# Second layer norm: who adds the seventh residual unit, and where the first inverse roots stand

### What does this kernel compute?

```python
x = x + xattn(_layernorm(x), ctx_1024, ctx_1024, Wq, bq, Wk, bk, Wv, bv, Wo, bo)   # x: 1 x 2048 x 256
x = x + ffn(_layernorm(x), W_in, b_in, W_out, b_out)

def _layernorm(x, axis=-1, eps=1e-05):
    m = jnp.mean(x, axis=axis, keepdims=True)
    v = jnp.var(x, axis=axis, keepdims=True)
    return (x - m) / jnp.sqrt(v + eps)

def ffn(x, W_in, b_in, W_out, b_out):
    x_sim = quantize_a16(x)           # one scale from max |x| over all of x
    hidden = gelu(x_sim @ quantize_w8(W_in) + b_in)
    return quantize_a16(hidden) @ quantize_w8(W_out) + b_out
```

### What does the change do?

Unit 6 joins unit 4 in `POOL_SUMS`. On ScalarE the first square root moves ahead of the copy of the last transposed unit, and the copy of unit 6's inverse comes behind that. On VectorE the first roots come directly behind the sum of unit 5, the sum of unit 6 is gone, and the statistics of unit 7 come ahead of those of unit 6.

```diff
-        POOL_SUMS = (4,)
+        POOL_SUMS = (4, 6)
...
             taken(0)
             turned(6)
+            deviation(0)
             turned(7)
-            deviation(0)
+            taken(1)
             normalise(0)
             transposed(0, 1)
             deviation(1)
...
             link(last)
             spreads(0)
             residual(5)
+            roots(0)
             statistics(5)
-            roots(0)
             statistics(4)
-            for i in (6, 7):
-                residual(i)
-                last = statistics(i)
-            link(last)
+            residual(7)
+            statistics(7)
+            link(statistics(6))
             spreads(1)
             largest(0)
             roots(1)
```

### Where does the old version spend its time?

One profiled execution on the slowest core, in us unless ns is written; L12 is line 12 of the kernel. 1 busy time (PEld: TensorE's weight loads), 2 busy tenths in 40 slices (PEclk: granted clock), 3 DMA queues, 4 the chain that ended last, 5 costly groups with the idle time before them and its releaser, 6 DMA issues.

```text
span 157.0 us, 2852 instructions
## 1 busy us (share of the span) xinstructions
PE 148.3 (94%) x1089; PEld 108.6 (69%) x1089; DVE 119.7 (76%) x264; ACT 89.9 (57%) x134; POOL 50.4 (32%) x64
## 2 busy tenths in 40 slices
PE   7999999999999899999999968999999999999980
PEld 5997476894897678799654945344444688888870
DVE  0108878563998899834598998799998979999961
ACT  3374525740033002732955879799999859999410
POOL 8004000008793000000003654299999900000002
PEclk9999999999999999999999999999999999999999
DMA  5999999200000000000000000000000000003307
GB/s 161 281 355 400 420 417 420 87 4 0 0 4 0 0 4 0 2 0 4 0 0 2 0 0 4 0 0 0 2 0 4 0 0 0 4 0 134 134 14 257
DMA packets 4253, 12.23 MB, mean 78 GB/s; under 512 B 608, under 2 KB 1120, under 8 KB 3728
## 3 DMA queue, kind: packets, MB, share of 16 engines
q1 hardware_dynamic: 3808, 11.85, 20.4%
q10 hardware_dynamic: 432, 0.20, 0.5%
HBM read 9.95 MB, written 2.10 MB: 77 GB/s over the span
## 4 chain that ended last, share of the span: by engine, by line
PE 81%; DVE 10%; ACT 3%; issue 1%; POOLq 1%; POOL 1%; DVEq 0%; ACTq 0%
PE ps L1265 17%; PE ps L1231 9%; PE ps L1034 9%; PE ps L1225 7%; PE ps L1055 6%; PE ps L1171 5%; PE ps L1046 5%; PE ps L1000 5%; PE ps L1185 3%; PE ps L1095 2%; PE ps L990 2%; DVE sm L879 2%; DVE sm L863 2%; ACT arena L550 2%; PE ps L1180 1%
## 5 line engine op out<-in xcount | busy, mean ns | idle before, releaser
L1265 PE MATMUL ps<-woutq,arena 128*128 128x256 f16 x256 | 28.3, 273 | 0.0
L1265 PEld LDWEIGHTS ps<-woutq,arena 128*128 128x128 f16 x256 | 25.1, 98 | 3.1
L614 ACT ACTIVATE arena<-ps,colv,sm 128x1024 f32<-128x1024 f32 (+1 forms) x19 | 19.2, 1080 | 1.4 <-PE ps L1231 1.3
L956 DVE SCALAR_TENSOR_TENSOR arena<-scr,sm,arena 128x1024 f16<-128x1024 int16 x16 | 19.5, 1280 | 0.4 <-ACT scr L648 0.4
L1231 PE MATMUL ps<-arena,winq 128*128 128x512 f16 x64 | 18.2, 379 | 0.3 <-DVE arena L915 0.3
L1225 PE MATMUL ps<-arena,winq 128*128 128x512 f16 x64 | 18.2, 379 | 0.1
L640 ACT ACTIVATE scr<-arena,sm 128x1024 int16<-128x1024 f32 x15 | 16.0, 1132 | 0.0
L1055 PE MATMUL ps<-wvo,arena 128*128 128x256 f32 x64 | 15.7, 388 | 0.0
L931 DVE TENSOR_REDUCE sm<-arena 128x1 f32<-128x1024 f32 x13 | 14.9, 1204 | 0.6 <-ACT arena L614 0.6
L1034 PE MATMUL ps<-arena,wqk 128*128 128x512 f32 x32 | 14.3, 595 | 0.0
L1055 PEld LDWEIGHTS ps<-wvo,arena 128*128 128x128 f32 x64 | 11.6, 190 | 2.9 <-issue 1.6
(11 more groups left out here) (198 smaller groups left out, 270.4 us busy)
## 6 DMA issues: line engine op xcount, KB each, us to landing
arena<-x_dram SPq DMA_DIRECT2D x4, 512.0 KB, 5.4
out_dram<-arena SPq DMA_DIRECT2D x7, 256.0 KB, 2.0
arena<-ctx_in_dram SPq DMA_DIRECT2D x3, 448.0 KB, 5.8
tabs<-tabr_dram SPq DMA_DIRECT2D x1, 1328.5 KB, 11.1
arena<-winT_dram SPq DMA_DIRECT2D x1, 1024.0 KB, 13.1
arena<-wout_dram SPq DMA_DIRECT2D x1, 1024.0 KB, 15.1
arena<-turn_dram SPq DMA_DIRECT2D x1, 1024.0 KB, 17.1
arena<-ctx_in_dram SPq DMA_DIRECT2D x2, 224.0 KB, 3.2
```

What stands on the lines that cost most here:

```text
L614: a.activation(H[:, f, t0:t0 + 512 * count], ps[:, b0:b0 + count, :].rearrange("p n c -> p (n c)"), ACT.Gelu, bias=colv[:, 6 + f:7 + f], s ...
L956: v.scalar_tensor_tensor(out=low_piece(n), in0=n16[:, n % 8, :], scalar=rf[:, f:f + 1], in1=piece(Hhi, n), op0=ALU.mult, op1=ALU.subtract) ...
L1265: last = t.matmul(o[:, 256 * (k % 2):256 * (k % 2) + 256], part[:, f, t0:t0 + 128] if part is Hhi else part[:, f % 4, t0:t0 + 128], woutq[ ...
```

### What were the times without the change?

| | before |
|---|---|
| median of 3 runs | 159.43 us (158.95 to 159.57) |
| profiled execution, own time | 158.91 us |
| its span | 157.0 us |
| PE busy | 148.3 us (94%) |
| DVE busy | 119.7 us (76%) |
| ACT busy | 89.9 us (57%) |
| POOL busy | 50.4 us (32%) |
| chain that ended last, by engine | PE 81%, DVE 10%, ACT 3%, issue 1%, POOL 1% |
| PEclk, all 40 slices | 9 tenths or more of full speed |

### What was expected?

VectorE was taken to set the time where the change acts, TensorE in the feed-forward part. The removed sum's 0.71 us plus 0.05 us from the roots gave 0.76 us, 0.7 us at the end: 158.7 us, range 158.2 to 159.4 us.

### Did it help?

New time over old: 0.9955, so close to no change.

| | before | after |
|---|---|---|
| median of 20 runs | 159.63 us | 159.19 us |
| ratio of after to before, 95% interval | | 0.9955 (0.9937 to 0.9973) |
| profiled execution, own time | 158.91 us | 160.01 us |
| its span | 157.0 us | 158.2 us |
| DVE busy | 119.7 us | 118.8 us |

What follows compares the result with a forecast made beforehand.

Steps and rivals of the forecast that it cites:

- The main cause: On VectorE, which sets the time there: removing the sum of unit 6 takes off 0.71 us, from 87.12 to 87.83.
- moving the roots takes nothing away but about 0.05 us: On VectorE: the roots' move removes no work, only fills the write latency behind the sum of unit 5, some 0.05 us.
- The early square root ahead of the last turned copy: On ScalarE: aggregates end at 83.96, so the root fits before the last turned copy at 84.59; inverse 7 isn't delayed.
- GpSimd's sum of unit 6 in time for VectorE: The added 1.29 us sum ends near 87.2; VectorE wants unit 6 at about 88.4, so it doesn't wait.
- GpSimd's first normalisation just off the path: Starts 0.6 us later, ends near 89.4; TensorE reaches the last unit of these transposes near 89.6.
- The rest follows unchanged: Second roots through first low products come 0.76 us earlier; the feed-forward part, bound by TensorE, follows unchanged.
- feared worse order in the feed-forward part: GpSimd's later normalisation delays first transposes and copies; feed-forward pipeline loses the gain and more: 160.0 us; slower by over 0.5%: 0.08.
- losses on the way: From the second half's stages to the kernel's end: 0.7 us of the 0.76 us saved was expected to arrive.

### Why was the prediction right, and where a step of it failed?

The prediction was 158.7 us against 159.43 us before, 0.46% less; measured were 159.19 against 159.63 us, a ratio of 0.9955 (0.9937 to 0.9973). Direction, range and the size of the saving held. The time itself was 0.5 us too low, 0.2 us of it because the kernel before had a median of 159.43 us over the 3 runs at hand and of 159.63 us over 20. The prediction's account of what the order of the roots is for did not hold.

**The main cause.** VectorE does one sum of 128x512 less, which took 0.71 us from its start to that of the next operation, in a stretch where VectorE sets the time. From TensorE's start on inverses 6 and 7 to its transposes of the second normalised half, 9.46 us became 8.61 us, and TensorE's last long run of products also came 0.84 us earlier. With the order changed and VectorE still adding unit 6, the same stretch took 9.34 us, so giving the sum to GpSimd on top of that order is worth 0.73 us, and the order by itself the other 0.12 us. That VectorE is the bound is shown: two more such sums there cost 1.20 us at those transposes and made the kernel 0.40% slower than before (0.03 to 0.76%).

**The claim that moving the roots takes nothing away but about 0.05 us** failed twice. Taken by itself the move is worth 0.12 us, since statistics that read the sum start 0.73 us behind its start and the roots, which don't read it, 0.60 us: with the order alone changed, 9.46 us became 9.34 us. And together with GpSimd's new sum it is worth 1.18 us. With the sum given to GpSimd and the roots left behind the statistics of unit 5, the stretch took 9.79 us and the kernel was 0.33% slower than before (0.08 to 0.59%). There, a refining step of the roots on 128x8 elements, which takes 0.17 us, stood still for 1.06 us until GpSimd's sum of unit 6 had ended. The change moves the roots ahead of that sum: they end at 86.43 us and the sum starts at 86.78 us, 0.35 us apart. The prediction took GpSimd's sum as free as long as its result was there in time, and didn't ask what VectorE runs beside it. It summed right by luck, because the order that it thought nearly worthless keeps the two apart.

When GpSimd was made to wait for the roots, with nothing else altered, 0.94 us of the 1.18 us came back in the trace. The measured time of that kernel, a ratio of 0.9993 (0.9963 to 1.0022), does not confirm it: the trace's 0.61 us ahead of the kernel before would make 0.9962.

The Trainium skill, SBUF — State Buffer, section "Who interferes with whom", says that a VectorE instruction with two SBUF inputs contends with a GpSimd instruction that reads SBUF, and that of the two the one that issues later is blocked until the earlier one is done. By that rule the refining steps (two inputs in SBUF) stall and the sums that read TensorE's bank and the statistics (one input) don't. The trace agrees: 0.17 us became 1.23 us, while four statistics beside GpSimd's sum took 1.40 us in all (a pair took 0.75 us before, with GpSimd idle), and the sum of unit 7 beside it took 0.67 us, as others do.

**The early square root ahead of the last turned copy** held: it ran from 84.66 to 84.96 us, the copy started at 85.25 us behind TensorE's transposes, and inverse 7 lost nothing.

**GpSimd's sum of unit 6 in time for VectorE** held: it ended at 88.05 us, and the statistics of units 7 and 6 started at 88.37 us and took no longer than any others.

**GpSimd's first normalisation just off the path** was a near miss. It started 0.7 us later (0.6 us was said), and the last of the first transposes did wait 0.2 us for it. Nothing came of it, as TensorE still had a wait of 0.35 us for the second half's blocks in front of it, left from 1.12 us. The margin is this small: with one more sum on GpSimd behind its two (1.3 us more) the second transposes came 0.99 us later (by TensorE's own path alone 0.89 us, the rest by the second roots, held up in their turn), and the kernel took 0.23% more than before (0.05% less to 0.52% more), so the gain was gone.

**The rest follows unchanged** held: in all eight profiles the last run of products came 33.05 to 33.06 us behind the second transposes. The feared worse order in the feed-forward part did not appear. The prediction took off a little for losses on the way (0.7 us at the end, of 0.76 us); the traces show 0.84 us, the medians 0.44 us and the ratio 0.72 us, with an interval from 0.43 to 1.01 us.

### What carries over to other kernels?

Work moved to GpSimd is priced by three things: what it takes off the bound engine, whether its result is there in time, and which VectorE instructions with two SBUF inputs run beside it; here the third (1.06 us) was larger than the gain (0.71 us), and a reordering of instructions avoided it. Look in a trace for small instructions of unusual duration that end together with one of GpSimd, as such a stall shows as busy time and as no wait. For a change of half a per cent, measure between two marks in the trace: the stretch repeated to 0.01 us in two executions of the changed kernel, while one profiled span came out 1.2 us longer than before, by its start and its last store, though 0.84 us had been saved.

### What did the runs show of the hardware that was not expected?

- A VectorE step on 128x8 elements took 1.23 us instead of 0.17 us beside a GpSimd sum of 128x512, and ended 0.03 us behind it; beside a GpSimd multiplication to 128x1024 f16 one took 0.68 us and ended 0.02 us behind it. Both are recorded as busy.
- The last store of 128 KB took 3.6 us to land in one execution of the changed kernel, and 2.2 to 2.3 us in another of it, before the change, and in the five other kernels.
